# A recommendation tower on one core: the next chunk's first lookups among the first round's gram groups, and one group of rows later in every round

### What does this kernel compute?

```python
e = jnp.stack([tbl_0[ids[:, 0]], tbl_1[ids[:, 1]], ..., tbl_25[ids[:, 25]]], axis=1)
combined = jnp.concatenate([e, r_dense_x[:, None, :]], axis=1)        # 2048 x 27 x 128
interact = jnp.einsum('bfd,bgd->bfg', combined, combined)
z = interact[:, _TRIU_I, _TRIU_J]                                     # 351 pairs of each sample
h = jnp.concatenate([z, r_dense_x], axis=1)
h = jnp.maximum(h @ W_top1 + b_top1, 0.0)                             # 479 -> 512
h = jnp.maximum(h @ W_top2 + b_top2, 0.0)                             # 512 -> 256
y = h @ W_top3                                                        # 256 -> 1
```

### What does the change do?

In every round the rows (0, 1) come behind the fourth lookup (number 3) instead of behind the third, and the third low part of the pairs comes between the halves of the fifth lookup. In the first round the four halves of the next chunk's first two lookups are spread over the gram groups of both tiles, the weights' low parts and the samples of tile 0 come behind three of them, and the rows (1, 1) are transposed into the tower's first PSUM bank (idle in that round) instead of tr_ps. The semaphores tr_ready and tr_evac become one for each tr_ps tile, since the order of uses is no longer the same in all rounds.

```diff
-        START = (rows_of(0, 0) + both(2) + rows_of(0, 1) + pairs[:2] + pairs_his[:2] + pairs_los[:2]
-                 + of(0, "dense vector") + look_up(3, 0) + look_up(3, 1) + pairs[2:] + looked_up(3) + pairs_his[2:]
-                 + pairs_los[2:] + both(4))
+        START = (rows_of(0, 0) + both(2) + pairs[:2] + pairs_his[:2] + pairs_los[:2] + of(0, "dense vector")
+                 + both(3) + rows_of(0, 1) + pairs[2:] + pairs_his[2:] + look_up(4, 0) + pairs_los[2:] + look_up(4, 1)
+                 + looked_up(4))
...
-                + split(6, 8) + both(2, AHEAD) + rows_of(0, 1) + split(8, 10) + both(3, AHEAD)
+                + split(6, 8) + both(2, AHEAD) + split(8, 10) + both(3, AHEAD) + rows_of(0, 1)
...
-        first_ahead = [step for step in ahead(AHEAD) if step[0] >= 0]
-        FIRST = (FILL + rows_of(1, 0) + grams_of(0, 0) + grams_of(0, 1) + rows_of(1, 1) + grams_of(0, 2)
-                 + grams_of(0, 3) + of(0, "weights lo", range(N_P + 3)) + samples_of(0, 0) + rows_of(1, 2)
-                 + first_ahead + samples_of(0, 1))
+        FIRST = (FILL + rows_of(1, 0) + grams_of(0, 0) + look_up(0, 0, 1, AHEAD) + grams_of(0, 1) + of(0, "first rows")
+                 + look_up(0, 1, 1, AHEAD) + grams_of(0, 2) + rows_of(1, 2) + grams_of(0, 3)
+                 + of(1, "first tile looked up", [0]) + look_up(1, 0, 1, AHEAD) + of(0, "weights lo", range(N_P + 3))
+                 + samples_of(0, 0) + grams_of(1, 0) + look_up(1, 1, 1, AHEAD) + of(1, "first tile looked up", [1])
+                 + grams_of(1, 1) + grams_of(1, 2) + grams_of(1, 3) + of(1, "second tile looked up", [0])
+                 + of(1, "second tile looked up", [1]) + samples_of(0, 1))
...
+            def transpose_first_rows(i):
+                unit = UNITS[1][1]
+                pe.wait_ge(rows_loaded[1][1], 16 * len(unit))
+                for k, f in enumerate(unit):
+                    last = nc.tensor.transpose(tower_ps[0][:, k * P:(k + 1) * P], rows[1][:, f, :], ident[:])
+                last.then_inc(first_rows_ready, 1)
...
+            def evac_first_rows(i):
+                unit = UNITS[1][1]
+                act.wait_ge(first_rows_ready, 1)
+                copy(vecs[:, P:NCOL, unit[0]:unit[-1] + 1],
+                     tower_ps[0][:, 0:len(unit) * P].rearrange("p (f n) -> p n f", n=P))
```

More of the change, by code:

```diff
@@ L161, in dlrm_tower @@
         rows_loaded = [[sem(f"rows_loaded{s}_{u}") for u in range(len(UNITS[s]))] for s in range(2)]
+        first_rows_ready = sem("first_rows_ready")
         dense_loaded = sem("dense_loaded")
@@ L167, in dlrm_tower @@
         dense_ready = sem("dense_ready")
-        tr_ready = sem("tr_ready")
-        tr_evac = sem("tr_evac")
+        tr_ready = [sem(f"tr_ready{b}") for b in range(2)]
+        tr_evac = [sem(f"tr_evac{b}") for b in range(2)]
         gram_ready = sem("gram_ready")
@@ L272, in dlrm_tower @@
         TR_USE = {tuple(at): n for n, at in enumerate(
-            [at for chunk, *at in FIRST if chunk == 0 and at[0] in ("looked up", "rows")])}
+            [["rows", 1, 1] if at == ["first rows"] else at for chunk, *at in FIRST
+             if chunk == 0 and at[0] in ("looked up", "rows", "first rows")])}
         assert [at for ahead in (1, 0) for chunk, *at in ROUND
@@ L294, in dlrm_tower, with tr_use, turns, tr_evacs @@
                      w2[2 * c * P:(2 * c + 2) * P, :].rearrange("(c p) h -> p c h", c=2)) for c in range(2)]
-        def transposed(s, u, chunks):
-            return TRS * (chunks - 1) + TR_USE["rows", s, u] + 1
+        def tr_use(i, n):
+            return TRS // 2 * i + n // 2 + 1
+        def turns(i, n):
+            assert TR_USE["rows", 1, 1] == TR_USE["looked up", LP - 1] + 2
+            return 2 if i == 0 and n == TR_USE["looked up", LP - 1] else 1
+        def tr_evacs(i, n):
+            return [TRS // 2 * i + (n + 2 - b) // 2 + 1 for b in range(2)]
         HALVES = [(0, 6), (6, NL)]
@@ L399, in gather_tile @@
                     if not first:
-                        pool.wait_ge(tr_ready, transposed(s, u, i))
+                        n = TR_USE["rows", s, u]
+                        if i == 1 and (s, u) == (1, 1):
+                            pool.wait_ge(first_rows_ready, 1)
+                        else:
+                            pool.wait_ge(tr_ready[n % 2], tr_use(i - 1, n))
                         pool.sem_inc(pool_gate)
@@ L420, in look_up @@
                 if h == 0:
-                    pe.wait_ge(tr_evac, TRS * i + n + 1)
+                    pe.wait_ge(tr_evac[n % 2], tr_use(i, n))
                 if h == 0 and first:
@@ L431, in look_up @@
                                                 start=first_k and part is table_hi, stop=last_k and part is table_lo)
-                    last.then_inc(onehot_used if d < DS - 1 else tr_ready, 1)
+                    if d < DS - 1:
+                        last.then_inc(onehot_used, 1)
+                    else:
+                        last.then_inc(tr_ready[n % 2], turns(i, n))
             def transpose_rows(i, s, u):
@@ L440, in transpose_rows @@
                     last = nc.tensor.transpose(out[:, k, :], rows[s][:, f, :], ident[:])
-                last.then_inc(tr_ready, 1)
+                last.then_inc(tr_ready[n % 2], 1)
+            def transpose_first_rows(i):
[4 more added lines that the diff above has]
+                last.then_inc(first_rows_ready, 1)
             def gram_products(i, s, r):
@@ L446, in gram_products @@
                     vectors_at = TR_USE["looked up", LP - 1] if s == 0 else TR_USE["rows", 1, len(UNITS[1]) - 1]
-                    pe.wait_ge(tr_evac, TRS * i + vectors_at + 3)
+                    for evac, count in zip(tr_evac, tr_evacs(i, vectors_at)):
+                        pe.wait_ge(evac, count)
                 n = s * GR + r
@@ L515, in drain_layer1 @@
                     pe.wait_ge(dense_ready, i + 2)
-                    pe.wait_ge(tr_evac, TRS * (i + 1) + 2)
+                    for evac, count in zip(tr_evac, tr_evacs(i, TRS - 1)):
+                        pe.wait_ge(evac, count)
                 elif m == 0:
@@ L551, in layer3 @@
                     last.then_inc(tower_ready, 1)
-            stages = {"rows": transpose_rows, "gram": gram_products, "pairs": pairs_up,
+            stages = {"rows": transpose_rows, "first rows": transpose_first_rows, "gram": gram_products, "pairs": pairs_up,
                       "layer1": layer1, "layer2": layer2, "layer3": layer3, "late layer3": late_layer3,
@@ L601, in make_onehots @@
                     if used % DS == DS - 1:
-                        dve.wait_ge(tr_ready, TRS * used_i + TR_USE["looked up", used // DS] + 1)
+                        n = TR_USE["looked up", used // DS]
+                        dve.wait_ge(tr_ready[n % 2], tr_use(used_i, n))
                     else:
@@ L695, in evac_lookup @@
                 n = TR_USE["looked up", p]
-                act.wait_ge(tr_ready, TRS * i + n + 1)
+                act.wait_ge(tr_ready[n % 2], tr_use(i, n))
                 at = len(GATHERED) + 2 * p
-                copy(vecs[:, :, at:at + 2], tr_ps[n % 2][:, :, 0:NCOL].rearrange("p t n -> p n t")).then_inc(tr_evac, 1)
+                copy(vecs[:, :, at:at + 2], tr_ps[n % 2][:, :, 0:NCOL].rearrange("p t n -> p n t")).then_inc(
+                    tr_evac[n % 2], turns(i, n))
             def evac_tile_lookup(i, p, s):
                 n = TR_USE["looked up", p]
-                act.wait_ge(tr_ready, TRS * i + n + 1)
+                act.wait_ge(tr_ready[n % 2], tr_use(i, n))
                 if s == TILES_PER_CHUNK - 1:
                     act.wait_ge(gram_ready, GRS * i)
+                elif i == 1:
+                    act.wait_ge(gram_ready, GR)
                 at = len(GATHERED) + 2 * p
@@ L708, in evac_tile_lookup @@
                 if s == TILES_PER_CHUNK - 1:
-                    done.then_inc(tr_evac, 1)
+                    done.then_inc(tr_evac[n % 2], 1)
             def evac_rows(i, s, u):
                 n, unit = TR_USE["rows", s, u], UNITS[s][u]
-                act.wait_ge(tr_ready, TRS * i + n + 1)
+                act.wait_ge(tr_ready[n % 2], tr_use(i, n))
                 src = tr_ps[n % 2][:].rearrange("p b (k n) -> p (b k) n", n=P)
                 copy(vecs[:, s * P:(s + 1) * P, unit[0]:unit[-1] + 1],
-                     src[:, 0:len(unit), :].rearrange("p f n -> p n f")).then_inc(tr_evac, 1)
+                     src[:, 0:len(unit), :].rearrange("p f n -> p n f")).then_inc(tr_evac[n % 2], 1)
+            def evac_first_rows(i):
[3 more added lines that the diff above has]
+                     tower_ps[0][:, 0:len(unit) * P].rearrange("p (f n) -> p n f", n=P))
             def dense_vector(i):
@@ L763, in _ @@
             stages = {"split": split_table, "weights hi": split_weights, "looked up": evac_lookup, "rows": evac_rows,
+                      "first rows": evac_first_rows,
                       "first tile looked up": lambda i, p: evac_tile_lookup(i, p, 0),
```

(4 more changed lines are left out.)

### What did one profiled run look like?

How to read it: one execution, slowest core, us unless ns; L and a number is a source line. 1 busy time by engine, 2 the same in 40 slices (tenths; PEclk the granted TensorE clock), 3 DMA queues, 4 the chain that set the end, 5 groups by cost and what they waited for, 6 DMA issues and landing times.

```text
span 361.0 us, 14250 instructions
## 1 busy us (share of the span) xinstructions
PE 330.9 (92%) x6320; PEld 312.2 (86%) x6320; DVE 277.4 (77%) x676; ACT 152.4 (42%) x271; POOL 247.0 (68%) x263
## 2 busy tenths in 40 slices
PE   0786888799999999999999999999999999999787
PEld 0776878799999999998989999998989999999686
DVE  4999999993998569981999659983898749941451
ACT  3374633424444352533434352443434343444532
POOL 5777777777777777777777777777777777772000
PEclk9998999999999999999999999999999999999999
DMA  6969322332224222332225222242225222220000
GB/s 221 331 209 287 94 60 59 83 95 57 60 56 141 53 56 61 97 96 58 54 61 140 55 54 57 72 130 56 53 60 131 65 57 56 58 66 25 4 3 3
DMA packets 17117, 30.97 MB, mean 86 GB/s; under 512 B 7488, under 2 KB 9152, under 8 KB 17056
## 3 DMA queue, kind: packets, MB, share of 16 engines
q0 software_dynamic: 8192, 16.79, 17.8%
q1 hardware_dynamic: 8864, 13.27, 12.0%
HBM read 30.03 MB, written 0.01 MB: 83 GB/s over the span
## 4 chain that ended last, share of the span: by engine, by line
PE 80%; DVE 7%; POOL 5%; issue 3%; DMA 2%; ACT 2%; DVEq 0%; POOLq 0%
PE tr_ps L429 36%; PE gram_ps L454 14%; PE tower_ps L476 7%; PE tr_ps L440 7%; PE tower_ps L477 6%; PE tower_ps L478 6%; POOL rows L403 5%; DVE onehot L605 4%; DVE work L622 3%; DMA rows<-in_tbl,idx 2%; PE tower_ps L472 1%; ACT work L680 1%; ACT vecs L680 1%; PE tr_ps L476 1%; PE tower_ps L548 1%
## 5 line engine op out<-in xcount | busy, mean ns | idle before, releaser
L403 POOL DMA_INDIRECT rows<-in_tbl,idx x256 | 246.2, 962 | 79.5 <-issue 77.1
L605 DVE TENSOR_TENSOR onehot<-ids_bc,row_no 128x1024 fp32r<-128x1024 int16 x145 | 167.3, 1212 | 6.0 <-DMA ids_bc<-in_lookup_ids 5.8
L429 PE MATMUL tr_ps<-onehot,table_hi 128*128 128x256 f32 x580 | 147.2, 293 | 12.8 <-DVE table_lo L574 11.2
L429 PE MATMUL tr_ps<-onehot,table_lo 128*128 128x256 f32 x580 | 141.8, 283 | 0.0
L429 PEld LDWEIGHTS tr_ps<-onehot,table_hi 128*128 128x128 f32 x580 | 111.5, 192 | 14.5 <-issue 11.1
L429 PEld LDWEIGHTS tr_ps<-onehot,table_lo 128*128 128x128 f32 x580 | 112.0, 193 | 0.0
L680 ACT ACTIVATE vecs<-tr_ps 128x512 f32<-128x512 f32 (+2 forms) x94 | 72.1, 774 | 93.0 <-PE tr_ps L429 80.3
L680 ACT ACTIVATE work<-gram_ps 128x208 f32<-128x208 f32 x64 | 34.8, 543 | 67.0 <-PE gram_ps L454 65.2
L622 DVE STREAM_TRANSPOSE work<-work 128x32 f32<-128x32 f32 x416 | 52.4, 192 | 12.8 <-ACT work L680 12.6
L454 PEld LDWEIGHTS gram_ps<-vecs 128*26 128x26 f32 x4096 | 45.3, 103 | 18.3 <-ACT work L680 3.3
L454 PE MATMUL gram_ps<-vecs 128*26 128x26 f32 x4096 | 56.8, 191 | 4.7 <-ACT work L680 2.0
(11 more groups left out here) (63 smaller groups left out, 309.2 us busy)
## 6 DMA issues: line engine op xcount, KB each, us to landing
work<-in_lookup_tbl SPq DMA_DIRECT2D x8, 512.0 KB, 5.8
rows<-in_tbl,idx POOLq DMA_INDIRECT x256
ids_bc<-in_lookup_ids SPq DMA_DIRECT2D x7, 384.0 KB
ids_bc<-in_lookup_ids SPq DMA_DIRECT2D x9, 256.0 KB
raw_w<-in_lookup_tbl SPq DMA_DIRECT2D x2, 512.0 KB, 6.7
dense_next<-in_x_cols SPq DMA_DIRECT2D x8, 128.0 KB
raw_w<-in_w_rows SPq DMA_DIRECT2D x3, 256.0 KB, 6.5
raw_w<-in_W_top SPq DMA_DIRECT2D x2, 256.0 KB, 2.9
```

The costliest lines, as they stand in the source:

```text
L403: pool.indirect_dma_start(out=rows[s][:, f, :], out_offset=None, in_=tables[IN_SLOT[f]][:, :], in_offset=bass.IndirectOffsetOnAxis(ap=idx[ ...
L429: last = nc.tensor.matmul(tr_ps[n % 2][:, t, 0:NCOL], part[:, 2 * p + t, d * KD + k, :], place(LP * DS * i + step)[:, k, t, :], start=firs ...
L605: nc.vector.tensor_tensor(place(count).rearrange("p k t n -> p k (t n)"), ids_bc[:, 2 * p:2 * p + 2, :].rearrange("p t n -> p (t n)").unsq ...
```

### How long did it take before?

| | before |
|---|---|
| median of 3 runs | 365.68 us |
| profiled execution, its own time | 363.24 us |
| its span | 361.0 us |
| TensorE (PE) busy | 330.9 us, 92% |
| VectorE (DVE) busy | 277.4 us, 77% |
| ScalarE (ACT) busy | 152.4 us, 42% |
| GpSimd (POOL) busy, nearly all of it issuing gathers | 247.0 us, 68% |
| TensorE busy in 40 us of the middle (170 to 210, 250 to 290) | 39.5 us |
| VectorE busy in the same stretches | 32.7 us, 32.6 us |
| granted TensorE clock | 0.83 in 30 to 40 us, 1.00 in nearly all other stretches |

### Faster or slower?

Run time went up by 1.4%.

The changed kernel takes 369.94 us, the median of 4 runs (368.69 to 370.4), beside 365.26 us for the kernel before in the same comparison (363.06 to 367.79): a ratio of 1.0141 with a 95% interval of 1.0101 to 1.018 (the two medians alone divide to 1.0128). By the medians it is 4.7 us slower. The profiled execution took 369.74 us with a span of 367.2 us. The profiled one of before (363.24 us) was at the low end of its own runs, so the two traces stand 6.2 us apart in span, more than the medians.

What follows compares the result with a forecast made beforehand. VectorE was taken to set the pace in the first round, TensorE in later rounds. 365.7 + 0 for the earlier lookups + 2.0 for one wait, less a few tenths for gathered rows, gave about 367.3 us, range 364.0 to 370.3.

Steps and rivals of the forecast that it cites:

- 2.0 us for one wait: Tower's first layer, round 1: third low part ends at 80.6 us behind two more one-hots, so TensorE waits about 2 us.
- a wait on gathered rows: Wait that goes away with the change; the forecast took a few tenths of a us off the time for it.
- VectorE paces the first 75 us: First round: VectorE is full, first two low parts end near 74.6 us as before; lookups among gram groups gain about 0.
- Nothing more than that wait is lost in round 1: Round 1 behind the late third low part: the sum held only the 2.0 us and no further loss.
- In later rounds TensorE is the full engine and VectorE has slack: Rounds behind the first: the new order on VectorE was said to cost and give nothing there, so no term.
- The new place of the rows (0, 1): Later rounds: costs and gives nothing; makes the gather's deadline some 3.7 us later, which matters only if TensorE gets ahead.
- The way to the other side: First round: TensorE's earlier lookups pull VectorE's stream forward, some 3 us of idle time come back, 362.7 us; no separate chance.

### Why was the prediction right about the step and wrong about its size?

**The main cause.** The change is slower because the third low part of the pairs, a 0.41 us step of VectorE, was put behind two more one-hots, which take 2.3 us together, while TensorE's first tower layer waits for it. (Round 1 is the first that has a tower; the round ahead of it, called the first round, has none.) With this step alone put back in the changed kernel the time was 363.43 us instead of 369.94. With this step alone moved in the kernel before it was 370.81 us beside 364.58. So the step costs about 6 us: 6.2 by the second pair, 6.5 by the first, or 5.8 when each time of the first pair is set against the kernel before in its own comparison (365.26 and 364.58 us). The rest of the change gives a little back.

The forecast was 367.3 us from 365.7: 2.0 us for one wait, less some 0.4 us for a wait on gathered rows. The spans of the two traces are 6.2 us apart: 2.1 us by the start of the first layer in round 1, 1.2 us right behind it, and 2.9 us in the rounds behind. The last two terms stood in the sum as nothing. The measured 369.94 us lies inside the stated range of 364.0 to 370.3 and within 2%, but near the top of the range, and no term of the sum leads there: that it lies inside is owed to the width of the range.

**VectorE paces the first 75 us, so the lookups among the gram groups buy nothing: right.** VectorE was busy 10.00 of 10 us from 70 to 80 in both kernels, and the first two low parts ended at 74.58 us before and 74.41 after, although TensorE had done its lookups earlier. The kernel before with only the first round's gram groups and lookups reordered gave 364.54 us, a ratio of 0.9997 (0.9967 to 1.0028).

**The third low part comes at about 80.2 us and ends at 80.6, and TensorE waits about 2 us for it in round 1: right.** It started at 79.99 and ended at 80.40, and the layer began at 80.61 after a wait of 2.04 us.

**Nothing more than that wait is lost in round 1: wrong by 1.2 us.** From the first to the second group of the layer it was 2.29 us before (78.52 to 80.81) and 3.48 us after (80.61 to 84.09). TensorE's granted clock fell right behind the wait. Busy times by stretch in the changed kernel, the clock third from the end:

```profile
78.00:80.60 2.60, 0.57 (x5) 0.38 (x5) 2.60 (x4) 0.80 (x1) 1.99 (x3) 1.00 0.20 54
81.00:82.00 1.00, 1.00 (x7) 1.00 (x6) 0.53 (x1) 0.00 (x0) 0.92 (x1) 0.51 0.22 66
82.00:83.00 1.00, 1.00 (x6) 0.88 (x5) 0.00 (x0) 0.00 (x0) 0.69 (x2) 0.50 0.20 57
83.00:84.00 1.00, 1.00 (x65) 0.90 (x64) 0.37 (x1) 0.38 (x1) 0.69 (x2) 0.50 0.09 25
84.00:85.00 1.00, 1.00 (x19) 0.95 (x9) 0.05 (x1) 0.55 (x1) 0.70 (x2) 0.78 0.20 57
85.00:87.00 2.00, 2.00 (x76) 1.83 (x76) 0.42 (x1) 0.45 (x2) 1.70 (x2) 1.00 0.26 74
```

It stood at 1.00 from 68 us up to the wait, at 0.50 (1.2 of 2.4 GHz) for some 3 us behind it, and was back from 85 us on. The kernel before has 1.00 in each of these stretches. The Trainium skill ("TensorE: Matmul & The Clock Gate", section "What's actually happening") says that the throttled clock is the default and that activity releases it. The rows agree on the release: TensorE was busy all through 81 to 85 us, and the clock came back from 0.50 to 1.00.

**In later rounds TensorE is the full engine and VectorE has slack, so nothing is charged there: wrong, and this is the step that failed.** The prediction charged the late low part once, for round 1. VectorE's slack is a mean over the round, 32.7 busy us of 40. What counts is the room behind this one step, from its end to the start of the layer that waits for it. In the kernel before, round 2, it was 0.90 us. VectorE's timeline of the kernel before:

```profile
114.51 1.22 DVE L605 TENSOR_TENSOR onehot_later<-ids_bc,row_no 128x1024 fp32r<-128x1024 int16 x1 [1.06 <-DMA ids_bc<-in_lookup_ids]
115.64 2.35 DVE L605 TENSOR_TENSOR onehot<-ids_bc,row_no 128x1024 fp32r<-128x1024 int16 x2
117.91 0.41 DVE L574 TENSOR_TENSOR pairs_lo<-tower_ps,pairs_hi 95x256 fp32r<-95x256 f32 x1
...
158.70 0.41 DVE L574 TENSOR_TENSOR pairs_lo<-tower_ps,pairs_hi 95x256 fp32r<-95x256 f32 x1
...
199.53 0.41 DVE L574 TENSOR_TENSOR pairs_lo<-tower_ps,pairs_hi 95x256 fp32r<-95x256 f32 x1
...
241.45 0.41 DVE L574 TENSOR_TENSOR pairs_lo<-tower_ps,pairs_hi 95x256 fp32r<-95x256 f32 x1
...
282.84 0.41 DVE L574 TENSOR_TENSOR pairs_lo<-tower_ps,pairs_hi 95x256 fp32r<-95x256 f32 x1
...
322.79 0.42 DVE L574 TENSOR_TENSOR pairs_lo<-tower_ps,pairs_hi 95x256 fp32r<-95x256 f32 x1 [3.09 <-ACT pairs_hi L680]
```

In round 2 VectorE waits for the ids of the next lookups (1.06 us), and with that its spare time is spent ahead of the one-hots, where it helps nothing; behind them it works without a gap, and the low part ends at 118.32 for a layer that begins at 119.22. The two one-hots now ahead of it take 2.26 us (77.73 to 79.99 in the changed kernel). The room in each round of the kernel before, taken off these 2.26 us, gives the waits of the changed kernel nearly as they were measured (us):

| round | 1 | 2 | 3 | 4 | 5 | 6 | 7 |
|---|---|---|---|---|---|---|---|
| low part ends, before | 78.30 | 118.32 | 159.11 | 199.94 | 241.86 | 283.25 | 323.21 |
| layer starts, before | 78.52 | 119.22 | 160.49 | 201.79 | 243.02 | 284.28 | 325.48 |
| room | 0.22 | 0.90 | 1.38 | 1.85 | 1.16 | 1.03 | 2.27 |
| 2.26 less the room | 2.04 | 1.36 | 0.88 | 0.41 | 1.10 | 1.23 | - |
| wait measured, changed | 2.04 | 1.20 | 0.86 | 0.76 | 0.91 | 0.75 | none |

In round 7 VectorE is idle right ahead of the low part, for 3.09 us before and 3.83 us after, so no one-hot holds it back there. So the waits, 7.0 us by the room and 6.5 measured, could have been read off the trace of the kernel before. Not all of it is lost: from round 3 to round 4 the changed kernel took 41.29 us in spite of its wait of 0.76, and the kernel before 41.30.

With the old place restored in round 1 alone, the kernel still took 367.89 us, 3.3 us more than the kernel before, and its round 2 waited 1.67 us. From there to the whole changed kernel is another 2.1 us: that is what round 1 adds. It is less than the 3.3 us by which round 1 itself is longer (2.1 by the late start and 1.2 by the clock). The traces show where the difference goes: behind round 1 the layer slips by another 3.2 us up to round 7 in the changed kernel, and by 4.5 us with round 1 put back, so a TensorE that is already late loses less in the rounds behind. The Trainium skill ("Perfetto Trace Analysis", section "Tensor Engine Instruction (MATMUL, LD_WEIGHTS)") says that VectorE's execution queue is strictly first in, first out; the traces agree, for the low part's operand was ready (ScalarE's high part ended at 75.95 us in the changed kernel) four microseconds before its turn at 79.99.

**The new place of the rows (0, 1) costs and gives nothing but a few tenths for a wait on gathered rows: slightly off.** The changed kernel with only the low part put back is 1.1 us faster than the kernel before (ratio 0.9961, 0.9935 to 0.9988), with a narrow range of 363.18 to 363.92 where the kernel before has 362.9 to 366.86. The traces suggest why, but no run isolates it, and it is not a wait saved in the later rounds: between round 1 and round 7 the layer takes 247.10 us in that kernel and 246.96 in the kernel before. With the rows (0, 1) in their old place in the filling, TensorE waits for their gather, ScalarE copies them out late, and only then splits the last two tables, for which VectorE can have to wait: 1.11 us where only the first round was reordered (rows transposed from 32.0 us) and 1.35 us where only the low part was moved (from 32.3 us), but nothing in the profiled execution of the kernel before (from 31.49 us). In the three profiled kernels with the rows behind the fourth lookup VectorE's table splits came at 34.91 to 35.14 us with no idle time ahead of them. By the traces of these six kernels the old place exposes VectorE's pace to when a gather lands, and the new one does not; that this is the 1.1 us is not shown.

**The way to the other side, 3 us won from the idle time of the first round, did not occur.** No trace shows VectorE pulled forward by more than 0.2 us.

### What carries over to other kernels?

An engine's mean busy share says nothing about one step in its list: take the end of that step, the start of what waits for it, and the difference is all that may be put ahead of it. Here 0.2 to 1.9 us stood there in rounds 1 to 6, and 2.3 us were inserted, on an engine with 18% of idle time. Do it in every round, since the room differs from one to the next. When a reorder moves several things, the short step that the bottleneck engine waits for should be kept ahead of work that is only done in advance. Before filling idle time on one engine, ask whether the engine that feeds it is full: if it is, the idle time moves and does not shrink.

### What did the runs show of the hardware?

A wait of 2.04 us on TensorE was followed by about 3 us at a granted clock of 0.50 and went with another 1.2 us of time. With the low part alone moved a wait of 2.23 us was followed by 0.50 too, from 84 to 86 us. The waits of 0.75 to 1.20 us in the changed kernel's later rounds left the clock at 1.00, and so did one of 1.67 us with round 1 put back. A wait of 2.08 us at 66.7 us in the kernel before left it at 1.00 too (its stretch 60 to 70 has 1.00), so the length of a wait of this size does not settle by itself whether the clock falls.
